# A selective scan whose outputs are weighted by ScalarE on turned tiles: four channel tiles at a time, all 16 states

## The edit

A unit is now four channel tiles by half a sequence, 16 units of 64 rows (a row is one state of one channel tile). GpSimd makes one state's input for the four tiles in one instruction. All 16 states are turned by TensorE; the turned blocks of the four tiles lie side by side, so that ScalarE scales 512 columns by one C value for each partition. VectorE multiplies nothing by C. The recurrence writes SBUF in place for every state, and one copy saves the last columns of four tiles. PSUM holds four sums in place of two and two banks of states. The loads of a unit are four times as large and have two buffers in place of four, and the gated output is written into the buffer of its gate, which is stored from there before it is filled again.

```diff
-TURNED = N_ST // 2
+GROUP = 4
+UNITS = HALVES * KC // GROUP
 BLOCKS = CHUNK // P
-LATE = 5
+STATE_SLOTS = 4
+TURN_SLOTS = 16
+LATE = 7
 BEHIND = 2
-KEPT = 4
-UNITS = HALVES * KC
-SLOTS = 4
+GATE_AT, WEIGH_AT = 2, 8
+SKIP_AT = 4
...
-        b_all, c_all = sb("b_all", [P, HALVES, N_ST, CHUNK]), sb("c_all", [P, HALVES, N_ST // 2, CHUNK])
-        c_cols = sb("c_cols", [P, B, HALVES, BLOCKS, TURNED])
-        c_col = sb("c_col", [P, HALVES, BLOCKS, TURNED])
-        h_T = sb("h_T", [P, KEPT, BLOCKS, P])
-        xs, dt, sz = (sb(n, [P, SLOTS, CHUNK]) for n in ("xs", "dt", "sz"))
-        w = sb("w", [P, 2, CHUNK])
-        hb = sb("hb", [P, QUADS, QUAD, CHUNK])
-        y = sb("y", [P, 2, CHUNK])
+        b_all = sb("b_all", [P, HALVES, N_ST, CHUNK])
...
+        hb = sb("hb", [P, STATE_SLOTS, GROUP, CHUNK])
+        h_T = sb("h_T", [P, TURN_SLOTS, GROUP, P])
+        xs, dt, sz = (sb(n, [P, 2, GROUP, CHUNK]) for n in ("xs", "dt", "sz"))
+        w = sb("w", [P, 2, GROUP, CHUNK])
...
-        hs = ps("hs", [P, 2, CHUNK])
...
-        y_acc = [ps(f"y_acc{i}", [P, CHUNK]) for i in range(2)]
+        turn_b = [ps(f"turn{i}", [P, GROUP, P]) for i in range(2)]
+        y_acc = [ps(f"y_acc{c}", [P, CHUNK]) for c in range(GROUP)]
...
+        def back(b, i, r):
+
+            i, r = i + r // ROWS, r % ROWS
+            return b + i // UNITS, i % UNITS, r // BLOCKS, r % BLOCKS
+
+        def place(b, i, n, k):
+            return state_no(b, i, n) * BLOCKS + k
...
-                    sp.dma_start(tile[:, i % SLOTS], piece(dram, b, i)).then_inc(in_loaded[i % SLOTS], 16)
+                    sp.dma_start(tile[:, i % 2], piece(dram, b, i)).then_inc(in_loaded[i % 2], 16)
+
+            def load_b(b, h):
+                for j in range(QUADS):
+                    sp.dma_start(b_all[:, h, j * QUAD:(j + 1) * QUAD],
+                                 bc_d[b, j * QUAD:(j + 1) * QUAD, h * CHUNK:(h + 1) * CHUNK].partition_broadcast(P))\
+                      .then_inc(b_loaded[h][j], 16)
...
+            for b in range(B):
+                sp.dma_start(c_rows[:, b], bc_d[b, N_ST:]).then_inc(rows_loaded, 16)
             load(0, 0)
...
+            load_b(0, 0)
+            load(0, 1)
+            load_b(0, 1)
...
-                    sp.wait_ge(gated, b * UNITS + i + 1 + 2)
-                    sp.dma_start(piece(yg_d, b, i), y[:, i % 2]).then_inc(stored[i % 2], 16)
-
-                    if i + SLOTS < UNITS:
...
+                    if i % 2 and not last:
+
+                        sp.wait_ge(input_done, state_no(b, i + 1, 0))
+                        load_b(b + 1, i // 2)
+                    sp.wait_ge(gated, (unit_no(b, i) + 2) * GROUP)
+                    sp.wait_ge(in_loaded[i % 2], 48 * (b * (UNITS // 2) + i // 2 + 1))
+                    sp.dma_start(piece(yg_d, b, i), sz[:, i % 2]).then_inc(stored[i % 2], 16)
+                    if not last or i + 2 < UNITS:
+
+                        sp.wait_ge(stored[i % 2], 16 * (b * (UNITS // 2) + i // 2 + 1))
+                        load(b + (i + 2) // UNITS, (i + 2) % UNITS)
...
-                        pool.wait_ge(turned, v * TURNED + (j + 1) * QUAD // 2)
-                        pool.tensor_tensor(hb[:, j], b_all[:, i // KC, j * QUAD:(j + 1) * QUAD],
-                                           w[:, i % 2].unsqueeze(1).broadcast_to([P, QUAD, CHUNK]), ALU.mult).then_inc(input_done, 1)
...
+                        pool.wait_ge(turned, (state_no(b, i, n) + 1) * BLOCKS)
+                        pool.tensor_tensor(hb[:, n % STATE_SLOTS], w[:, i % 2],
+                                           b_all[:, i // 2, n].unsqueeze(1).broadcast_to([P, GROUP, CHUNK]), ALU.mult)\
+                            .then_inc(input_done, 1)
...
-                for k in range(BLOCKS):
-                    last = act.activation(h_T[:, o % KEPT, k], turn_b[o % 2][:, k], ACT.Copy, scale=c_col[:, i // KC, k, o:o + 1])
-                last.then_inc(h_T_done, 1)
...
+            def scale(b, i, n, k):
+                v = place(b, i, n, k)
+                act.wait_ge(turned, v + 1 + STATE_SLOTS * BLOCKS)
+
+                act.wait_ge(added, v + 1)
+                act.activation(h_T[:, (n * BLOCKS + k) % TURN_SLOTS], turn_b[k % 2][:], ACT.Copy,
+                               scale=c_col[:, i // 2, k, n:n + 1]).then_inc(h_T_done, 1)
...
+                    for r in range(ROWS):
+                        n, c = divmod(r, GROUP)
+
+                        act.wait_ge(scanned, place(b, i, n, c) + 1)
+                        act.activation(decay[c % 2][:], dt[:, i % 2, c], ACT.Exp,
+                                       scale=a_neg[:, i % 2 * GROUP + c, n:n + 1]).then_inc(decay_done, 1)
+                        if i == 0 and r == LATE:
+
+                            act.wait_ge(h_T_done, b * TURN_STEPS + 2)
+                            act.activation(c_col[:], c_cols[:, b], ACT.Copy).then_inc(col_done, 1)
+                            act.wait_ge(col_done, b + 1)
+                        if not first or i or r >= LATE:
+                            scale(*back(b, i, r - LATE))
...
+            def turn_block(b, i, n, k):
+
+                if k == 0 and i < 2:
+                    pe.wait_ge(kept, (b * 2 + i) * N_ST + n + 1)
+                elif k == 0:
+                    pe.wait_ge(scanned, place(b, i, n + 1, 0) + 2)
+
+                pe.wait_ge(h_T_done, place(b, i, n, k) + 1)
+                for c in range(GROUP):
+                    last = pe.transpose(turn_b[k % 2][:, c], hb[:, n % STATE_SLOTS, c, k * P:(k + 1) * P], ident[:])
+                last.then_inc(turned, 1)
+
+            def add(b, i, n, k):
+                pe.wait_ge(h_T_done, place(b, i, n, k) + 1 + 2)
+                for c in range(GROUP):
+                    last = pe.matmul(y_acc[c][:, k * P:(k + 1) * P], h_T[:, (n * BLOCKS + k) % TURN_SLOTS, c], ident[:],
+                                     start=False, stop=n == N_ST - 1 and k == BLOCKS - 1, is_transpose=True)
                 last.then_inc(added, 1)
...
-                        pe.matmul(y_acc[i % 2][:], ident[:], hb[:, 2 * o // QUAD, 2 * o % QUAD], start=False, stop=False)
-
-                        n = 2 * o + 1
-                        pe.wait_ge(scanned, v * N_ST + n + 1 + 2)
-                        if i < KC:
-                            pe.wait_ge(kept, (b * KC + i) * TURNED + o + 1)
-
-                        pe.wait_ge(h_T_done, v * TURNED + o + 1)
-                        for k in range(BLOCKS):
-                            last = pe.transpose(turn_b[o % 2][:, k], hb[:, n // QUAD, n % QUAD, k * P:(k + 1) * P], ident[:])
-                        last.then_inc(turned, 1)
-                        if o >= BEHIND:
...
+                    for r in range(ROWS):
+                        turn_block(b, i, *divmod(r, BLOCKS))
+                        if r < BEHIND:
+                            if not first or i:
+                                add(*back(b, i, r - BEHIND))
+                        elif SKIP_AT <= r < SKIP_AT + GROUP:
+                            skip_term(b, i, r - SKIP_AT)
+                        elif r >= SKIP_AT + GROUP:
+
+                            done = min(2 * (r - SKIP_AT - GROUP), r - BEHIND)
+                            for q in range(done, min(done + 2, r - BEHIND + 1)):
+                                add(b, i, *divmod(q, BLOCKS))
...
-                if not odd:
-                    if h == 0:
-                        dve.tensor_copy(state[:, c, n:n + 1], hs[:, m % 2, CHUNK - 1:])
-                    dve.tensor_tensor(hb[:, j, q], hs[:, m % 2], c_all[:, h, m], ALU.mult).then_inc(hc_done, 1)
-                elif h == 0:
-                    dve.tensor_copy(state[:, c, n:n + 1], hb[:, j, q, CHUNK - 1:]).then_inc(kept, 1)
...
+            def gate(b, i, c):
+                if c == 0:
+                    dve.wait_ge(added, (unit_no(b, i) + 1) * ROWS + TURN_SLOTS)
+                dve.tensor_tensor(sz[:, i % 2, c], y_acc[c][:], sz[:, i % 2, c], ALU.mult).then_inc(gated, 1)
+
+            def keep(b, i, n):
+
+                dve.wait_ge(scanned, place(b, i, n + 1, 0) + 2)
+                if i < 2:
+                    dve.tensor_copy(state[:, i * GROUP:(i + 1) * GROUP, n], hb[:, n % STATE_SLOTS, :, CHUNK - 1]).then_inc(kept, 1)
+
+            def weigh(b, i, c):
+                if c == 0:
+                    dve.wait_ge(in_loaded[i % 2], 48 * (b * (UNITS // 2) + i // 2 + 1))
+                dve.tensor_tensor(w[:, i % 2, c], dt[:, i % 2, c], xs[:, i % 2, c], ALU.mult).then_inc(w_done, 1)
...
-            turn(B - 1, True)
+                    for r in range(ROWS):
+                        n, c = divmod(r, GROUP)
+                        if c == 0:
+                            dve.wait_ge(input_done, state_no(b, i, n) + 1)
+                        dve.wait_ge(decay_done, place(b, i, n, c) + 1)
+                        dve.tensor_tensor_scan(hb[:, n % STATE_SLOTS, c], decay[c % 2][:], hb[:, n % STATE_SLOTS, c],
```

(163 more changed lines are left out.)

34 lines of the change are left out of this document (14 added, 20 removed).

## The program it belongs to

```python
def step(h, inp):
    u_t, dt_t, B_t, C_t = inp
    dA = jnp.exp(dt_t[:, :, None] * A[None])                 # one decay for each channel, state and step
    h = h * dA + (dt_t * u_t)[:, :, None] * B_t[:, None, :]  # the recurrence
    y = jnp.einsum('bdn,bn->bd', h, C_t)                     # weighted by C, summed over the 16 states
    return (h, y)
...
y = y + x * D[None, :, None]
y = y * jax.nn.silu(z)
```

## The kernel as it stood

| what | value |
|---|---|
| time, median of three | 5043.78 us |
| the profiled execution | 5034.64 us, of which the profile spans 5033.1 us |
| busy in all: PE, DVE, ACT, POOL | 79%, 64%, 45%, 40% |
| VectorE's scans, 128x512, without a carried state | 512 instructions, 1256 and 1263 ns each |
| VectorE's scans with a carried state | 512 instructions, 1398 and 1418 ns each |
| VectorE's products with C | 512 instructions, 763 ns each |
| GpSimd's inputs, 128x2048 | 256 instructions, 4522 ns each |
| ScalarE's decays, 128x512 | 1024 instructions, 697 ns each |
| ScalarE's scaled copies, 128x128 | 2048 instructions, 360 ns each |
| TensorE's blocks turned there and back, 128x128 | 2048 of each, 281 and 273 ns each |
| VectorE's first and last gate | 2748.2 and 4312.9 us from the start |

### Profiler output for the unedited kernel

How to read it: one execution, slowest core, us unless ns; L and a number is a source line. 1 busy time by engine, 2 the same in 40 slices (tenths; PEclk the granted TensorE clock), 3 DMA queues, 4 the chain that set the end, 5 groups by cost and what they waited for, 6 DMA issues and landing times. The chain is left out here.

```text
span 5033.1 us, 63330 instructions
## 1 busy us (share of the span) xinstructions
PE 3966.0 (79%) x18391; PEld 2307.7 (46%) x18391; DVE 3209.6 (64%) x5081; ACT 2246.7 (45%) x5080; POOL 1992.1 (40%) x968
## 2 busy tenths in 40 slices
PE   8999999999779997999964766776776776695661
PEld 3444444444357775565532343343334334583220
DVE  2553554535442223477877999999999999486114
ACT  1332323323232222345443777777777777441120
POOL 4331323313012221022235776776777677440330
PEclk8999999999889998999987999999999999897885
DMA  3112221121120002222215123132231311364997
GB/s 109 58 37 60 68 85 43 51 59 51 60 77 25 25 34 88 73 97 101 90 68 152 43 93 93 43 93 73 63 93 43 93 42 36 140 215 170 310 303 243
DMA packets 198512, 465.19 MB, mean 92 GB/s; under 512 B 21761, under 2 KB 23425, under 8 KB 197697
## 3 DMA queue, kind: packets, MB, share of 16 engines
q1 hardware_dynamic: 175728, 392.99, 24.4%
q0 software_dynamic: 18256, 60.19, 4.2%
q10 hardware_dynamic: 4224, 8.39, 0.4%
HBM read 282.95 MB, written 127.94 MB: 82 GB/s over the span
## 5 line engine op out<-in xcount | busy, mean ns | idle before, releaser
L1399 POOL TENSOR_TENSOR sc_hb<-sc_b_all,sc_w 128x2048 f32<-128x2048 f32 x256 | 1157.7, 4522 | 460.4 <-PE sc_turn L1481 390.0
L1472 PE MATMUL sc_y_acc<-sc_hb,sc_ident 128*128 128x512 f32 x1024 | 583.2, 652 | 453.9 <-DVE sc_hb L1517 451.4
L1431 ACT ACTIVATE sc_decay<-sc_dt,sc_a_neg 128x512 f32<-128x512 f32 x1024 | 713.4, 697 | 402.7 <-DVE sc_hs L1541 383.3
L1417 ACT ACTIVATE sc_h_T<-sc_turn,sc_c_col 128x128 f32<-128x128 f32 x2048 | 573.7, 360 | 9.4 <-PE sc_turn L1481 9.4
L340 ACT ACTIVATE at_probs<-at_sc_T 128x512 f32<-128x512 f32 (+3 forms) x768 | 319.1, 503 | 271.8 <-PE at_sc_T L430 221.9
L1472 PEld LDWEIGHTS sc_y_acc<-sc_hb,sc_ident 128*128 128x128 f32 x1024 | 154.3, 190 | 608.2 <-DVE sc_hb L1517 608.2
L1481 PEld LDWEIGHTS sc_turn<-sc_ident,sc_hb 128*128 128x128 f32 x2048 | 237.9, 142 | 371.1 <-issue 199.3
L1517 DVE TENSOR_TENSOR sc_hb<-sc_hs,sc_c_all 128x512 f32<-128x512 f32 x512 | 390.8, 763 | 0.0
L1541 DVE TENSOR_TENSOR_SCAN sc_hs<-sc_decay,sc_state,sc_hb 128x512 f32<-128x512 f32 x256 | 363.0, 1418 | 0.0
L1541 DVE TENSOR_TENSOR_SCAN sc_hb<-sc_decay,sc_state,sc_hb 128x512 f32<-128x512 f32 x256 | 358.0, 1398 | 0.0
L517 DVE TENSOR_REDUCE at_part_max<-at_misc 128x1 f32<-128x512 f32 (+3 forms) x512 | 287.9, 588 | 107.7 <-PE at_misc L399 52.0
(11 more groups left out here) (263 smaller groups left out, 8019.9 us busy)
## 6 DMA issues: line engine op xcount, KB each, us to landing
ex_w<-in_w SPq DMA_DIRECT2D x32, 1536.0 KB, 9.2
sc_b_all<-bc_d SPq DMA_DIRECT2D x32, 1024.0 KB, 15.5
ex_w<-in_w SPq DMA_DIRECT2D x32, 768.0 KB, 12.5
at_q_st<-at_high SPq DMA_DIRECT2D x128, 128.0 KB, 3.5
sz_d<-fr_sz SPq DMA_DIRECT2D x64, 256.0 KB, 2.0
xs_d<-fr_xs SPq DMA_DIRECT2D x64, 256.0 KB, 2.1
dt_d<-fr_soft SPq DMA_DIRECT2D x64, 256.0 KB, 2.1
sc_dt<-dt_d SPq DMA_DIRECT2D x64, 256.0 KB, 3.3
```

What stands on the lines that cost most here:

```text
L1399: pool.tensor_tensor(hb[:, j], b_all[:, i // KC, j * QUAD:(j + 1) * QUAD], w[:, i % 2].unsqueeze(1).broadcast_to([P, QUAD, CHUNK]), ALU.mu ...
L1417: last = act.activation(h_T[:, o % KEPT, k], turn_b[o % 2][:, k], ACT.Copy, scale=c_col[:, i // KC, k, o:o + 1])
L1431: act.activation(decay[n % 2][:], dt[:, i % SLOTS], ACT.Exp, scale=a_neg[:, i % KC, n:n + 1]).then_inc(decay_done, 1)
L1472: pe.matmul(y_acc[i % 2][:], ident[:], hb[:, 2 * o // QUAD, 2 * o % QUAD], start=False, stop=False)
```

## Expected

VectorE was taken to bound the scan, with a floor of about 1285 us after the change. From 5044 us, 312 came off and 50 and 13 went on: 4795 us, forecast as 4800 us, between 4740 and 4890.

## Measured

New time over old: 0.9581, so faster.

The changed kernel takes 4831.77 us (median of four runs, 4822.39 to 4842.33), against 5042.91 us for the kernel before in the same comparison: 211 us less. The ratio is 0.9581, with a 95% interval of 0.9552 to 0.9609. The forecast was 4800 us.

A forecast was written before the change was run, and what follows sets the result against it.

The forecast's parts named there:

- VectorE bounds the stage and that products were on its path: Scan stage: VectorE is the bound; taking 512 products with C off it, 0.58 us each, saves 297 us.
- the gates, weighings and copies would cost only their work: VectorE in the scan: 128 gates and weighings stay; most small copies of last columns go, perhaps 15 us saved.
- late decays would cost 50 us: Scan: with only two decay buffers any late copy delays a scan, adding 0.05 us a row, 50 us.
- ScalarE's pace: Scan: a decay and a 512-column copy out of PSUM per row take 1.1 to 1.15 us with overlap.
- TensorE's blocks: Scan: four blocks turned and four turned back per row, 0.39 us and about 0.47 us, 0.86 us together.
- its clock: TensorE in the scan: granted clock should stay at 0.99, since it works more densely than before.
- The strongest way to a slower kernel: Scan: TensorE's clock falls to 1.2 GHz, 1.72 us a row, kernel near 5205 us; chance of slower 0.06.
- Start and drain: Larger first load before anything can start, and last rows that drain, add 10 to 15 us.

## Afterwards

### Why the prediction was right in direction and range, and 32 us short

**The main cause.** The change takes 512 products with C off VectorE, in a scan stage that VectorE bounds. Leaving them out of the kernel before, with nothing moved to another engine, took 261 us off the kernel's time by itself, and 276 us off the stage. The change as a whole gave 211 us, because it also made VectorE wait inside two kinds of small instruction until GpSimd's running instruction ended: the weighings (dt times xs for the next unit) and the copies of last columns. That is 108 us of record time above the medians. With both kinds of wait avoided, by one-column copies and later weighings, the same kernel was another 97 us faster (4729.97 us, ratio 0.9389).

**That VectorE bounds the stage and that products were on its path: right.** It was busy 393.6 of 400 us before. The estimate of 0.58 us for each product from the distance between starts gives 297 us. Leaving them out alone made the stage 276 us shorter, and in that run the weighings took 968 ns where the gates took 673, 19 us in all, which is most of the rest.

**That the gates, weighings and copies would cost only their work: wrong, and the step that failed.** The prediction left the weighings as they were and gave the copies 15 us of gain. Measured, the weighings went from a mean of 797 to 1416 ns, and the copies from 512 short ones, never over 239 ns, to 128 with a mean of 617 ns and a greatest of 3760. In one unit, the weighing that began at 3085.53 us ended 0.55 us after GpSimd's instruction, and the copy that began at 3093.90 us ended with the next one, to within 0.03 us; all 15 long weighings and all 43 long copies of the trace end so. Two things made it so, and a third probably helped:

- The kernel before weighed the next unit while GpSimd, finished with its own, waited for just that (49.9 us of GpSimd's waiting over 32 times, by the waits). The change put the weighings at state 8 of 16, in the middle of GpSimd's work. Moving them to state 14 brought every one to 692 ns or less, and 36 us.
- One copy of four columns waits for GpSimd, where copies of one column do not. Four single copies fell inside a GpSimd instruction and took 0.30 us together; with them the kernel was 47 us faster.
- GpSimd's share of the time rose from 286 of 400 us before to 1162 of 1411 us, 72% to 82%, so there is less room beside it. No run tries this alone. But with only the products left out, and the weighings where the kernel before has them, they already averaged 968 ns, so their place is not all of it.

The Trainium skill has this as a rule in SBUF — State Buffer, section "Who interferes with whom": VectorE and GpSimd share one pair of SBUF ports as an exclusive lock, and a VectorE instruction with two SBUF inputs, beside a GpSimd instruction that reads SBUF, or a VectorE copy in a two-port mode, contends for it, where the one that comes second is blocked until the first has finished. The traces agree: the wait ends with GpSimd's instruction, and the 15 GpSimd instructions that began 0.10 to 0.18 us after a weighing had begun took 4.90 to 4.97 us in place of 4.54. The Trainium skill in VectorE: DVE Perf Modes, section "Mode 2×_2P — use both read ports for one tensor", asks for SBUF on both sides and an outermost dimension, of those longer than one, that is even, or odd and equal in source and destination. A copy of four columns within SBUF meets this, and a copy of one column has no such dimension; the 3760 ns of the first against at most 147 of the second, in the kernel with one-column copies, agree with it. By the rule of the Trainium skill on who interferes, an instruction with at most one SBUF input does not contend. The scans read their decays from PSUM, and none of the 1024 took over 1.29 us.

**That late decays would cost 50 us: too much.** The prediction added 50 us because there are only two decay buffers. VectorE waited 19.6 us for decays, once for 5.9, but its idle time in the whole stage stayed as it was (32.2 us before, 31.3 after), and the 1024 scans took only 6 us longer from start to start. ScalarE's pace was put at 1.1 to 1.15 us a row. It was 1.18 us (decays start at 3301.49 and 3302.67 us, one scaled copy between), level with the 1.18 us of a scan that carries a state. This error of some 45 us and the unforeseen waits of 108 us have opposite signs, so it is partly luck that the sum was only 32 us out.

**TensorE's blocks: right; its clock: wrong, at little cost.** Turning four blocks took 0.42 us of weight loads and turning four back 0.47 us, as before. The granted clock was to stay at 0.99, because TensorE works more densely. It was 0.94 over the stage, and ScalarE waited 15.6 us for turned blocks in all, so it cost little. With both kinds of wait taken away it was 0.98:

```profile
2691.50:4312.90 1621.40, 1138.38 (x5246) 634.73 (x5246) 1589.21 (x2174) 1208.46 (x3073) 1153.20 (x255) 0.99 0.24 71
```

```profile
2691.50:4102.40 1410.90, 1177.81 (x8320) 953.21 (x8320) 1379.62 (x1276) 1238.35 (x2050) 1162.39 (x255) 0.94 0.20 67
```

```profile
2691.50:4010.00 1318.50, 1151.53 (x8320) 913.62 (x8320) 1285.78 (x1659) 1235.01 (x2050) 1158.79 (x256) 0.98 0.22 74
```

These are the busy times of the stage by engine (stretch, length, then PE, PEld, DVE, ACT and POOL with counts, clock, DMA share, GB/s), of the kernel before, of the changed kernel, and of the changed kernel with one-column copies and later weighings. In the last, TensorE and ScalarE do the same work as in the second in 92 us less, and VectorE's busy time has fallen by 94 us. The strongest way to a slower kernel, a fall to the lower level of 1.2 GHz for the whole stage and 5205 us, did not come.

**Start and drain, 10 to 15 us: too much.** The first scan started at the same time, 2691.47 against 2691.49 us, in spite of the larger first load. The last gates waited 5.8 us for the last rows, against 3.6 before. No weighing but the first waited for its load.

**The sum, redone from the traces:** 297 us of products, 17 us of copies by their distance between starts (512 at about 0.05 us, 128 at about 0.06) and 1 us less idle time of VectorE come off, and 108 us of waits and 6 us of longer scans go on: 201 us, against 211 measured. Of the 10 us that are missing, 6 are the price of a product: by the distance to the next start each took 0.592 us on average and not 0.58, 303 us in all. This is an account of one trace before and one after, and its small terms are not experiments; the products, the copies and the place of the weighings were each tried by themselves.

### What to carry to other kernels

Where VectorE bounds a stage and GpSimd streams beside it, price every VectorE instruction by its form as well as its size: ask whether it has two SBUF inputs or copies several elements for each partition within SBUF (four and one were tried here), and what GpSimd is running when it starts. Place such instructions where GpSimd is waiting for VectorE anyway, or use a form that doesn't wait. Merging small instructions into one can cost more than it saves, and a mean far above the median in a group that shows no idle time is how this looks in a profile.

### What the runs showed of the hardware that was not expected

- A 128x4 copy within SBUF took 0.14 us in the gaps of GpSimd and up to 3.76 us beside it; in the two runs that had 128x1 copies in its place, 512 each, none took over 0.16 us, though 181 and 194 of them lay wholly inside a GpSimd instruction.
- Halving GpSimd's instruction (4.57 to 2.40 us) cut the longest weighing from 3.90 to 2.93 us and the longest copy from 3.76 to 2.30, but the waiting in all only from 108 to 90 us, and the mean weighing went from 1416 to 1519 ns. Between two weighings that a scan separates, GpSimd's next instruction gets in first.
- When a weighing and GpSimd meet, the delay is seen on both sides: GpSimd's instruction that began at 3083.96 us, 0.17 us after a weighing began, took 4.91 us instead of 4.53. There are 15 of this kind, which began 0.10 to 0.18 us after a weighing and took 4.90 to 4.97 us.
